# Six local-attention layers on one core: weighted sums in quarter tiles, merged banks, double-buffered weights and a new order; row normalisation moved into the attention before

## The chip, the core and the metric

One core of a Trainium2 chip. The metric is the device time of one launch in microseconds, the median of three runs. All work is in float32, but for a few bfloat16 helpers.

## What is computed

Sixteen sequences of 256 tokens with 128 channels pass through four stages, each on layer-normalised rows and added to its input: a selective scan (Mamba), a mixture of experts, full attention with 16 heads of 8 channels, and a stack of six local layers. The stack is the part that the change is mostly about. Cut to what matters:

```python
for i in range(6):
    s = shift_tokens(x)                    # second half of the channels from the token before
    q, k, v = split(s @ Wqkv[i], 3)        # 16 heads of 64 channels, so 3 x 1024 columns
    q, k = l2norm(q) * qs, l2norm(k) * ks  # then rotary tables
    attn = softmax(8 * q @ k.T over a window of the own 32 tokens and the 32 before)
    x = concat(attn @ v) @ Wo[i] + x
    s = shift_tokens(x)
    n = layernorm(s) * g + b
    x = (a * gelu(gate)) @ W2[i] + b2 + x  # a, gate = split(n @ W1[i] + b1), 341 columns each
```

The stack takes the layer-normalised rows as its `x`, and the rows as they were before that normalisation are added at the very end.

## The kernel before, in words

`X` holds all 4096 rows in SBUF. After full attention (`full_attention`, line 998), `normalise_all` (line 2375) runs alone: VectorE takes the moments of the 32 tiles (line 115), GpSimd the power (line 140), SyncE stores `X` to memory (line 2386), and VectorE normalises in place (line 2395). Then `local_layers` (line 1451) begins.

In `local_layers` an item is one sequence in one layer, 96 in all. Each engine runs a hand-written list of steps, `turn(a, b, c, d)`, once for each new item: `a` is the newest item and `d` the one three items older, so four items are in work at once, and an item goes through four turns. Engines meet through semaphores alone; every engine takes its own list strictly in order, so a step that waits holds up all that stands behind it in its list. The steps, with their lines:

- SyncE (line 1674): `attention_rows` and `ff_rows` copy the shifted rows of a sequence by three DMAs each (lines 1644 to 1646) to `xs` and `xf`; `values_down` (lines 1663, 1664) makes `Vs`, the values moved down by 32 tokens; `load_qkv` (line 1616) loads the projection weights of a layer in two halves, and `load_later` the other weights.
- TensorE (list at line 1884): `turn_x` transposes the shifted rows (1737); `project(0..11)` makes q, k and v in twelve matmuls of 512 columns over the two banks `ps_w` (1756), six for each 128 tokens: two of q, two of k and two of v; `turn_qk` transposes the finished q and k (1766) through the bank `ps_t`; `scores` adds the mask (1780) and makes the scores in 64x32 tiles (1789) in the banks `ps_s`; `turn_probs` transposes the probabilities (1801) into `ps_p`; `weigh(g)` makes the weighted sums (1818) in `ps_o`; `out_proj` (1833) too; `turn_normed` (1844), `gated` (1857) and `ff_out` (1870, 1873) are the feed-forward part in `ps_f`. `T_BANK`, `O_BANK` and `F_BANK` say in which order the uses of a bank follow, and a step waits for the reader of the use before it.
- ScalarE (2039): copies out of PSUM, squares, exponentials, `gelu`; functions of another table cost a table load.
- VectorE (2214): `rotate` (2112, 2114) reads `ps_w`; `sum_squares`; `maxima`, `lower`, `sums`, `invert`, `normalise` are the softmax; `add_attention` (2161) adds the output projection to `X`; `ff_stats` (2169 to 2175) waits for `xf`; `ff_norm` (2183); `multiply` (2195); `add_ff` (2203) ends an item.
- GpSimd (2340): `add`, `clamp`, `refine`, `scale` for q and k (2297 to 2326), and `ff_rstd` (2334), the power for the feed-forward norm.

`weigh(g)` takes four heads: each matmul holds 128 keys by 64 channels as weights and moves 64 columns of `PTz`, in which the half that doesn't belong is zero. ScalarE fills `PTz` by two copies of 64 partitions (1982, 1983). A float32 matmul of this kernel shows as two records, each with a weight load of its own. The list of TensorE before ends a turn with `a.turn_qk(1, 0)`, and from `out_proj` on it reads:

```python
c.out_proj(); a.turn_qk(0, 0); a.project(8); a.project(9); b.turn_probs(0); a.turn_qk(0, 1)
b.scores(1); b.turn_probs(1); a.turn_qk(0, 2); d.ff_out(); a.turn_qk(0, 3); b.weigh(0); a.turn_qk(1, 0)
# next turn
b.project(10); b.turn_qk(1, 1); b.project(11); d.turn_normed()
```

## Time and profile before

| | us |
|---|---|
| median of three runs (lowest, highest) | 4567.06 (4564.09, 4567.58) |
| the profiled execution: its time | 4563.17 |
| its span in the trace | 4561.4 |
| local layers, first to last instruction of the stretch | about 1214 to 4550 |
| full attention | about 770 to 1180 |

Busy shares over the span: TensorE 91%, VectorE 81%, ScalarE 73%, GpSimd 57%. A busy share is no bound by itself: what counts is which wait comes last. The record of a matmul is longer than its distance to the next one, so the pace is read from starts, not from durations. "Idle before" in a row is the time that the engine stood still ahead of the instruction, with what ended it; "issue" means that nothing in the trace was waited for but the instructions themselves.

### The profile page before, as it was taken

Reading aid. Unit: us, or ns where it says so; the run is one execution under the profiler, and the core shown is the slowest. Engines: PE = TensorE matmul, PEld = TensorE weight load, DVE = VectorE, ACT = ScalarE, POOL = GpSimd, SP = SyncE. Lnnn points to the kernel's source line nnn. Section 1 sums busy time; section 2 is a strip of 40 time slices with the busy share of each in tenths; the row PEclk is TensorE's granted clock in tenths of the full one; section 3 lists DMA queues with packets and bytes.
Section 4 is the critical chain, followed back from the end, with each engine's and each line's share of the span. In section 5 each row is a group of like instructions: output and inputs, shape, how many; then the busy total and the mean of one; then the engine's idle time right before and its main releaser. Section 6 shows DMA issues by size and latency. Waiting matters only on the chain. (4 is left out here: it accounts for less than half of the span.)

```text
span 4561.4 us, 146871 instructions
## 1 busy us (share of the span) xinstructions
PE 4151.4 (91%) x58830; PEld 3056.0 (67%) x58830; DVE 3686.5 (81%) x7146; ACT 3310.8 (73%) x6164; POOL 2579.3 (57%) x3075
## 2 busy tenths in 40 slices
PE   6888877899499998999999999999989999999996
PEld 4666655677267776777767777777767777677775
DVE  4999966566488887888878888888878888888884
ACT  5777722455378887888878887788878888788885
POOL 1777733111266665666656666666656666566662
PEclk8999978899799999999999999999999999999997
DMA  1000010433111111211111111111111111111111
GB/s 28 15 15 15 11 23 6 58 56 55 51 51 35 42 34 48 52 34 35 42 48 44 43 35 45 45 43 42 34 47 48 38 35 43 47 35 43 33 39 53
DMA packets 188693, 176.18 MB, mean 39 GB/s; under 512 B 130927, under 2 KB 171128, under 8 KB 177144
## 3 DMA queue, kind: packets, MB, share of 16 engines
q1 hardware_dynamic: 184952, 166.45, 15.6%
q8 instruction: 470, 7.70, 0.7%
q14 instruction: 199, 1.63, 0.1%
q10 hardware_dynamic: 3072, 0.40, 0.1%
HBM read 23.82 MB, written 4.20 MB: 6 GB/s over the span
## 5 line engine op out<-in xcount | busy, mean ns | idle before, releaser
L2297 POOL TENSOR_TENSOR l_qk<-l_qk,l_t 128x512 f32<-128x512 f32 x768 | 973.3, 1273 | 563.2 <-DVE l_t L2114 562.8
L1756 PE MATMUL l_ps_w<-l_Wqkv,l_sT 128*128 128x512 f32 x2304 | 1157.3, 611 | 24.2 <-DVE l_t L2114 11.9
L2326 POOL TENSOR_TENSOR l_qk<-l_qk,l_rn 128x512 f32<-128x512 f32 x768 | 798.6, 1050 | 21.4
L1942 ACT ACTIVATE l_sq<-l_ps_w 128x512 f32<-128x512 f32 x768 | 460.6, 600 | 225.1 <-PE l_ps_w L1756 219.4
L1756 PEld LDWEIGHTS l_ps_w<-l_Wqkv,l_sT 128*128 128x128 f32 x2304 | 394.4, 191 | 254.3 <-issue 188.6
L2099 DVE TENSOR_REDUCE l_n<-l_sq 128x8 f32<-128x512 f32 x768 | 509.4, 674 | 66.7 <-ACT l_sq L1942 50.5
L1766 PE MATMUL l_ps_t<-ident,l_qk 128*128 128x128 f32 x3072 | 471.3, 276 | 10.7 <-POOL l_qk L2326 4.1
L1766 PEld LDWEIGHTS l_ps_t<-ident,l_qk 128*128 128x128 f32 x3072 | 354.8, 141 | 99.8 <-issue 78.1
L1818 PE MATMUL l_ps_o<-l_PTz,l_Vs 128*64 128x64 f32 x6144 | 404.7, 229 | 9.2 <-issue 7.9
L1818 PEld LDWEIGHTS l_ps_o<-l_PTz,l_Vs 128*64 128x64 f32 x6144 | 315.0, 138 | 128.3 <-ACT l_PTz L1983 80.9
L1818 PE MATMUL l_ps_o<-l_PTz,l_V 128*64 128x64 f32 x6144 | 386.9, 223 | 12.1 <-issue 12.1
L1833 PEld LDWEIGHTS l_ps_o<-l_Wo,l_oT 128*128 128x128 f32 x3072 | 357.9, 192 | 45.7 <-issue 45.7
L642 POOL TENSOR_TENSOR m_dBu<-m_Bs,m_du 128x512 f32<-128x512 f32 x256 | 325.5, 1279 | 99.6 <-ACT m_Bs L535 97.0
L1833 PE MATMUL l_ps_o<-l_Wo,l_oT 128*128 128x128 f32 x3072 | 358.6, 275 | 0.1
L1964 ACT COPY l_kT<-l_ps_t 128x512 f32<-128x512 f32 x384 | 224.3, 584 | 172.1 <-PE l_ps_t L1766 164.1
L1962 ACT COPY l_qT<-l_ps_t 128x512 f32<-128x512 f32 x384 | 225.1, 586 | 150.2 <-PE l_ps_t L1766 137.9
L1818 PEld LDWEIGHTS l_ps_o<-l_PTz,l_V 128*64 128x64 f32 x6144 | 317.6, 139 | 10.5 <-issue 10.5
L2112 DVE TENSOR_TENSOR l_qk<-l_ps_w,l_ownq 128x512 f32<-128x512 f32 x384 | 263.6, 686 | 71.7 <-ACT l_sq L1942 69.4
L2138 DVE TENSOR_REDUCE l_den<-l_ps_s 128x8 f32<-128x512 f32 x384 | 263.7, 687 | 68.8 <-ACT l_ps_s L1971 62.0
L577 DVE TENSOR_TENSOR_SCAN m_hs<-m_ps_dA,m_dBu 128x512 f32<-128x512 f32 x256 | 310.7, 1214 | 6.1 <-ACT m_ps_dA L543 6.0
L1789 PE MATMUL l_ps_s<-l_kT,l_qT 64*32 64x64 f32 x24576 | 288.1, 225 | 29.4 <-issue 29.4
L1789 PEld LDWEIGHTS l_ps_s<-l_kT,l_qT 64*32 64x32 f32 x24576 | 280.5, 105 | 43.7 <-issue 33.4
...
## 6 DMA issues: line engine op xcount, KB each, us to landing
l_Vs<-l_V SPq DMA_DIRECT2D x96, 768.0 KB, 5.4
...
l_Wqkv<-in_w_qkv_dram SPq DMA_DIRECT2D x12, 768.0 KB, 4.8
...
```

Source lines behind the costliest of these rows:

```text
L577: nc.vector.tensor_tensor_scan(hs[k % 4][:, :, :].rearrange("p j l -> p (j l)"), ps_dA[k % 2][:, :], dBu[k % RING][:, :, :].rearrange("p j ...
L642: nc.gpsimd.tensor_tensor(dBu[k % RING][:, :, :], Bs[k % RING][:, :, :], du[g][:, :].unsqueeze(1).to_broadcast([P, NS, SEQ]), ALU.mult).th ...
L1756: nc.tensor.matmul(ps_w[j % 2][:, :], sT[:, t * P:t * P + P], Wqkv[:, c * CH:c * CH + CH], start=True, stop=True).then_inc(qkv_made, 1)
L1766: ins = nc.tensor.transpose(ps_t[:, x * P:x * P + P], qk[:, 4 * t + c, x * P:x * P + P], ident[:, :])
L1789: ins = nc.tensor.matmul(ps_s[hf][WIN * c:WIN * c + WIN, c0:c0 + 2 * WIN], qT[s][r:r + D, 4 * G + j, w * WIN:w * WIN + WIN], kT[s][r:r + D ...
L1818: ins = nc.tensor.matmul(ps_o[D * y:D * y + D, c0:c0 + P].rearrange("p (e o q) -> p e o q", e=2, o=2)[:, :, odd, :], (V if odd else Vs)[s] ...
L1833: ins = nc.tensor.matmul(ps_o[:, t * P:t * P + P], oT[:, j, t * P:t * P + P], Wo[:, half_l, j, :].rearrange("p a n -> p (a n)"), start=(j ...
L1942: nc.scalar.activation(sq[c % 2][:, :], ps_w[j % 2][:, :], ACT.Square).then_inc(sq_done, 1)
L2099: nc.vector.tensor_reduce(n2[:, t, HC * c:HC * c + HC], sq[c % 2][:, :].rearrange("p (h e) -> p h e", h=HC), AX_X, ALU.add).then_inc(n2_ma ...
L2138: nc.vector.tensor_reduce(den[g % 2][:, :], ps_s[g % 2][:, :].rearrange("p (h k) -> p h k", h=8), AX_X, ALU.add).then_inc(summed, 1)
L2297: nc.gpsimd.tensor_tensor(qk[:, 4 * t + c, :], qk[:, 4 * t + c, :], t2[c % 2][:, :], ALU.add).then_inc(roped, 1)
L2326: nc.gpsimd.tensor_tensor(v, v, rn[:, t, HC * c:HC * c + HC].unsqueeze(2).to_broadcast([P, HC, D]), ALU.mult).then_inc(scaled, 1)
```

## The change

- `weigh(G)` takes eight heads. A matmul holds 64 keys by 64 channels and moves 32 columns, so the array is cut in four tiles of 64x64; two banks `ps_o` take the two halves of rows. 128 matmuls of an item take the place of 64, in two blocks for four. `PTz` becomes four buffers `PT` without zeros, each filled by one copy of 128 partitions. `ps_p` is gone: the transposed probabilities share `ps_f` with the feed-forward part.
- `Wqkv` has two buffers; the next layer's weights are asked for as one DMA after the turn of item 4 of a layer, ahead of the other weights (`Wo` in eight DMAs for four).
- The lists of all engines are new. In SyncE's, `values_down` now stands behind `ff_rows`, one item later. On VectorE `ff_stats` stands at the start of the next turn and `sums(2)`, `sums(3)`, `invert(2)` at the end of a turn. ScalarE loads a table by hand once a turn for twice.
- `normalise_all` is gone. In full attention, SyncE stores each sequence (`keep`), VectorE takes moments (`moments`, `spread`) and normalises (`norm_rows`) four to six turns behind, and GpSimd takes the power (`inverse`).

Cut to its core:

```diff
-    for b in range(SEQS):
-        stack(b)
+    def keep(b):
+        sp.wait_ge(x_ready, b + 1)
+        need(sp, stored, 16 * b)
+        at = slice(b * TPS, b * TPS + TPS)
+        sp.dma_start(store[:, at, :], X[:, at, :]).then_inc(stored, 16)
+    for b in range(SEQS + 4):
+        if b < SEQS:
+            stack(b)
+        if b >= 4:
+            keep(b - 4)
     sp.wait_ge(stack_in, COPIES * SEQS)
...
+    def inverse(b):
+        pool.wait_ge(var_ready, b + 1)
+        at = slice(b * TPS, b * TPS + TPS)
+        nc.gpsimd.tensor_tensor(scale[:, at], var[:, at], root[:, :], ALU.pow).then_inc(scale_ready, 1)
...
+    for b in range(SEQS + 7):
+        if b < SEQS:
+            parts(b)
+        if b >= 7:
+            inverse(b - 7)
...
+    def moments(b):
+        dve.wait_ge(x_ready, b + 1)
+        for t in range(TPS):
+            nc.vector.bn_stats(stats[:, b * TPS + t, :], X[:, b * TPS + t, :]).then_inc(bn_done, 1)
+    def spread(b):
+        dve.wait_ge(bn_done, TPS * (b + 1))
+        for t in range(b * TPS, b * TPS + TPS):
+            nc.vector.bn_aggr(mv[:, t, :], stats[:, t, :]).then_inc(aggr_done, 1)
+        dve.wait_ge(aggr_done, TPS * (b + 1))
+        nc.vector.tensor_scalar(var[:, b * TPS:b * TPS + TPS], mv[:, b * TPS:b * TPS + TPS, 1], EPS, None, ALU.add).then_inc(var_ready, 1)
+    def norm_rows(b):
+        dve.wait_ge(scale_ready, b + 1)
+        dve.wait_ge(stored, 16 * (b + 1))
+        for t in range(TPS):
+            at = b * TPS + t
+            ins = nc.vector.tensor_scalar(X[:, at, :], X[:, at, :], mv[:, at, 0:1], scale[:, at:at + 1],
+                                          ALU.subtract, ALU.mult)
+        ins.then_inc(x_normed, 1)
...
+            if b >= 4 and h == 5:
+                moments(b - 4)
+            if b >= 4 and h == 7:
+                spread(b - 4)
+            if b >= 6 and h == 13:
+                norm_rows(b - 6)
+    for b in range(SEQS - 4, SEQS):
+        if b >= SEQS - 2:
+            moments(b)
+            spread(b)
+        norm_rows(b)
+    dve.wait_ge(x_normed, SEQS)
...
+        Wqkv = sb("Wqkv", [P, 2, 3 * INNER])
...
-        PTz = [sb(f"PTz{i}", [P, 4, 4, 2, WIN]) for i in range(2)]
+        PT = [sb(f"PT{i}", [P, 4, 4, WIN]) for i in range(GROUPS)]
...
-        T_BANK = ((5, 1), ("x", 0), (6, 1), (7, 1), (0, 0), (1, 0), (2, 0), (3, 0), (4, 0))
-        O_BANK = ((1, 2), (2, 2), (3, 2), ("out", 2), (0, 1))
-        F_BANK = (("normed", 3), ("gated0", 3), ("gated1", 3), ("gated2", 3), ("out", 3))
+        T_BANK = ((4, 1), ("x", 0), (5, 1), (6, 1), (7, 1), (0, 0), (1, 0), (2, 0), (3, 0))
+        O_BANK = ((0, 2), (1, 2), ("out", 2))
+        F_BANK = (("probs0", 2), ("probs1", 2), ("normed", 3), ("probs2", 2), ("probs3", 2), ("gated0", 3), ("gated1", 3), ("gated2", 3), ("out", 3))
...
-    def load_qkv(l, k):
-        need(sp, qkv_made, 12 * SEQS * l - 3 + 3 * k)
-        cols = slice(k * 3 * CH, (k + 1) * 3 * CH)
-        sp.dma_start(Wqkv[:, cols], w_qkv[bass.ds(l, 1), :, cols].rearrange("a c n -> c (a n)")
-                     ).then_inc(wqkv_in[k], 16)
-    def next_qkv(l, b, k):
-        if b % SEQS == SEQS - 1:
-            new = l + (b + 1) // SEQS
-            if not isinstance(new, int) or 0 < new < LAYERS:
-                load_qkv(new, k)
+    def load_qkv(l):
+        need(sp, qkv_made, 12 * SEQS * (l - 1))
+        sp.dma_start(Wqkv[:, bass.ds(l % 2, 1), :].rearrange("p a n -> p (a n)"),
...
         rows = w_o[at, :, :].rearrange("a (m s x d) n -> s x d (a m) n", m=4, s=2, x=2)
         for y in range(2):
             for x in range(2):
-                sp.dma_start(Wo[D * y:D * y + D, h, 4 * x:4 * x + 4, :].rearrange("p a j n -> p (a j) n"),
-                             rows[y, x]).then_inc(later_in, 16)
+                for G in range(2):
+                    j = 4 * G + 2 * x
+                    sp.dma_start(Wo[D * y:D * y + D, h, j:j + 2, :].rearrange("p a j n -> p (a j) n"),
...
-        values_down(i - 2, (k - 2) % 2)
-        next_qkv(l, k - 2, 1)
-        next_qkv(l, k - 1, 0)
         attention_rows(i, (k) % SEQS)
         ff_rows(i - 3, (k - 3) % SEQS)
+        values_down(i - 1, (k - 1) % 2)
...
         if k == 4:
+            load_qkv(1)
             load_later(1)
...
+        def weigh(G):
+            if not live:
+                return
+            pe.wait_ge(pt_ready, GROUPS * n + 2 * G + 2)
+            if G == 0:
                 pe.wait_ge(vs_in[s], SHIFTV * (n // 2 + 1))
-            o_free(g)
-            for x in range(2):
-                for a in range(TPS):
-                    for odd in range(2):
-                        for y in range(2):
-                            j = 2 * x + y
-                            head = 8 * (g // 2) + 2 * j + g % 2
-                            c0 = x * SEQ + a * P
-                            ins = nc.tensor.matmul(
-                                ps_o[D * y:D * y + D, c0:c0 + P].rearrange("p (e o q) -> p e o q", e=2, o=2)[:, :, odd, :],
-                                (V if odd else Vs)[s][:, a, head * D:head * D + D],
-                                PTz[g % 2][:, j, 2 * a + odd, :, :],
-                                start=True, stop=True, skip_group_check=True)
+            o_free(G)
+            for hf in range(2):
+                for x in range(2):
+                    for a in range(TPS):
+                        for odd in range(2):
+                            c0 = ((hf * 2 + x) * TPS + a) * D + odd * WIN
+                            for e in range(2):
+                                r = D * e
+                                for y in range(2):
+                                    head = 8 * G + 4 * x + 2 * y + hf
+                                    ins = nc.tensor.matmul(
+                                        ps_o[e][D * y:D * y + D, c0:c0 + WIN],
+                                        (V if odd else Vs)[s][r:r + D, a, head * D:head * D + D],
+                                        PT[2 * G + hf][r:r + D, 2 * x + y, 2 * a + odd, :],
+                                        start=True, stop=True, skip_group_check=True)
             ins.then_inc(pv_done, 1)
...
         b.project(10)
-        b.turn_qk(1, 1)
+        b.turn_qk(1, 0)
+        c.turn_probs(0)
         b.project(11)
-        d.turn_normed()
         a.turn_x()
-        c.weigh(1)
+        c.turn_probs(1)
         a.project(0)
         a.project(1)
+        b.turn_qk(1, 1)
+        d.turn_normed()
+        c.weigh(0)
+        a.project(2)
+        b.turn_qk(1, 2)
         c.turn_probs(2)
-        b.turn_qk(1, 2)
+        a.project(3)
+        b.scores(0)
+        c.turn_probs(3)
+        b.turn_qk(1, 3)
+        a.project(4)
+        c.weigh(1)
         d.gated(0)
-        a.project(2)
-        c.weigh(2)
-        a.project(3)
-        c.turn_probs(3)
+        a.project(5)
+        a.project(6)
+        a.turn_qk(0, 0)
+        a.project(7)
+        b.scores(1)
+        a.project(8)
         d.gated(1)
-        b.turn_qk(1, 3)
-        b.scores(0)
-        c.weigh(3)
-        a.project(4)
-        a.project(5)
+        a.turn_qk(0, 1)
+        a.project(9)
+        a.turn_qk(0, 2)
         d.gated(2)
-        a.project(6)
-        a.project(7)
         c.out_proj()
-        a.turn_qk(0, 0)
-        a.project(8)
-        a.project(9)
-        b.turn_probs(0)
-        a.turn_qk(0, 1)
-        b.scores(1)
-        b.turn_probs(1)
-        a.turn_qk(0, 2)
+        a.turn_qk(0, 3)
         d.ff_out()
-        a.turn_qk(0, 3)
-        b.weigh(0)
-        a.turn_qk(1, 0)
...
             act.wait_ge(pt_turned, GROUPS * n + g + 1)
-            need(act, pv_done, GROUPS * n + g - 1)
-            src = ps_p[:, :].rearrange("p (b q) -> p b q", b=BLOCKS)
-            dst = PTz[g % 2][:, :, :, :, :].rearrange("p j c e q -> p (j c) e q")
-            nc.scalar.copy(dst[0:D, :, 0, :], src[0:D])
-            nc.scalar.copy(dst[D:P, :, 1, :], src[D:P]).then_inc(pt_ready, 1)
-        def outputs(g):
-            if not live:
-                return
-            act.wait_ge(pv_done, GROUPS * n + g + 1)
-            if g == 0:
+            need(act, pv_done, 2 * (n - 1) + g // 2 + 1)
+            nc.scalar.copy(PT[g][:, :, :, :].rearrange("p j c q -> p (j c q)"), ps_f[:, :]).then_inc(pt_ready, 1)
+        def outputs(G, e):
+            if not live:
+                return
+            act.wait_ge(pv_done, 2 * n + G + 1)
+            if G == 0 and e == 0:
                 need(act, wo_made, n)
-            chunk = 4 * (g % 2) + 2 * (g // 2)
-            nc.scalar.copy(oT[:, chunk:chunk + 2, :], ps_o[:, :].rearrange("p (j q) -> p j q", j=2)
+            dst = oT[:, 4 * G:4 * G + 4, :].rearrange("p m (a e q) -> p m a e q", a=TPS, e=2)
+            nc.scalar.copy(dst[:, :, :, e, :], ps_o[e][:, :].rearrange("p (m a q) -> p m a q", m=4, a=TPS)
                            ).then_inc(ot_ready, 1)
...
+        c.invert(3)
+        d.ff_stats()
+        c.normalise(2)
+        c.normalise(3)
         d.ff_norm()
-        c.maxima(3)
-        c.lower(3)
-        c.sums(2)
-        c.invert(2)
-        c.normalise(2)
-        c.sums(3)
         a.rotate(0, 0)
+        a.sum_squares(0, 0)
         a.rotate(0, 1)
-        c.invert(3)
-        a.sum_squares(0, 0)
-        c.normalise(3)
         a.sum_squares(0, 1)
-        d.multiply(0)
         a.sum_squares(0, 2)
+        a.rotate(0, 2)
         a.sum_squares(0, 3)
-        a.rotate(0, 2)
-        a.rotate(0, 3)
-        d.multiply(1)
         b.maxima(0)
         b.maxima(1)
         b.lower(0)
         b.lower(1)
+        a.rotate(0, 3)
         b.sums(0)
+        b.sums(1)
         b.invert(0)
+        b.invert(1)
         b.normalise(0)
+        b.normalise(1)
         a.rotate(1, 0)
         a.sum_squares(1, 0)
+        d.multiply(0)
+        a.rotate(1, 1)
         a.sum_squares(1, 1)
-        a.rotate(1, 1)
-        b.sums(1)
+        a.sum_squares(1, 2)
+        d.multiply(1)
+        b.maxima(2)
+        a.sum_squares(1, 3)
+        b.maxima(3)
+        a.rotate(1, 2)
+        d.multiply(2)
+        b.lower(2)
         c.add_attention()
-        b.invert(1)
-        d.multiply(2)
-        b.normalise(1)
-        a.sum_squares(1, 2)
-        a.sum_squares(1, 3)
-        a.rotate(1, 2)
+        b.lower(3)
         a.rotate(1, 3)
-        c.ff_stats()
-        b.maxima(2)
         d.add_ff()
-        b.lower(2)
+        b.sums(2)
+        b.sums(3)
+        b.invert(2)
...
         b.refine(1)
         b.scale(1, 0)
         b.scale(1, 1)
+        b.add(1, 2)
         d.ff_rstd()
-        b.add(1, 2)
+        b.add(1, 3)
         b.scale(1, 2)
-        b.add(1, 3)
+        b.scale(1, 3)
         a.add(0, 0)
         a.add(0, 1)
-        b.scale(1, 3)
+        a.add(0, 2)
         a.clamp(0)
-        a.add(0, 2)
         a.refine(0)
+        a.scale(0, 0)
         a.add(0, 3)
-        a.scale(0, 0)
+        a.scale(0, 1)
+        a.scale(0, 2)
         a.add(1, 0)
-        a.scale(0, 1)
+        a.clamp(1)
         a.add(1, 1)
-        a.scale(0, 2)
         a.scale(0, 3)
-        a.clamp(1)
```

## Rows read from the trace of the kernel before

**Rows 1.** Windows view, local layers (stretch; length, busy, per engine; clock; DMA share; GB/s)

```profile
1214.00:4550.00 3336.00, 3165.11 (x51264) 2326.65 (x51264) 2789.20 (x5395) 2633.42 (x4710) 2067.82 (x2599) 0.98 0.17 41
```

**Rows 2.** Timeline of VectorE, line 2203, once an item (start, length, what)

```profile
1718.36 0.41 DVE L2203 TENSOR_TENSOR X<-X,l_ps_f 128x256 f32<-128x256 f32 x1
...
1796.81 0.41 DVE L2203 TENSOR_TENSOR X<-X,l_ps_f 128x256 f32<-128x256 f32 x1
...
1830.20 0.41 DVE L2203 TENSOR_TENSOR X<-X,l_ps_f 128x256 f32<-128x256 f32 x1
...
2263.36 0.41 DVE L2203 TENSOR_TENSOR X<-X,l_ps_f 128x256 f32<-128x256 f32 x1
...
2339.75 0.41 DVE L2203 TENSOR_TENSOR X<-X,l_ps_f 128x256 f32<-128x256 f32 x1
```

**Rows 3.** Timeline of TensorE, parts of one turn

```profile
1842.39 0.41 PE L1780 MATMUL l_ps_s<-l_maskb,l_identb 64*32 64x512 bf16 x8
1842.61 1.46 PE L1789 MATMUL l_ps_s<-l_kT,l_qT 64*32 64x64 f32 x128
1844.00 0.34 PE L1818 MATMUL l_ps_o<-l_PTz,l_Vs 128*64 128x64 f32 x4
...
1845.08 1.98 PE L1756 MATMUL l_ps_w<-l_Wqkv,l_sT 128*128 128x512 f32 x4
...
1853.05 0.60 PE L1766 MATMUL l_ps_t<-ident,l_qk 128*128 128x128 f32 x4
1853.49 1.88 PE L1756 MATMUL l_ps_w<-l_Wqkv,l_sT 128*128 128x512 f32 x4
...
1865.34 0.38 PE L1844 MATMUL l_ps_f<-ident,l_xn 128*128 128x128 f32 x2
```

**Rows 4.** Timeline of VectorE in the same turn

```profile
1854.23 0.41 DVE L2161 TENSOR_TENSOR X<-X,l_ps_o 128x256 f32<-128x256 f32 x1
...
1861.70 0.49 DVE L2169 BATCH_NORM_STATS2 l_stats<-l_xf 128x6 f32<-128x128 f32 x2 [2.43 <-DMA l_xf<-X]
...
1864.22 0.94 DVE L2183 TENSOR_SCALAR l_xn<-l_xf,l_mv,l_rstd 128x128 f32<-128x128 f32 x2
```

**Rows 5.** Timeline of TensorE, selective scan, 128 weight and 64 moving columns

```profile
208.34 1.00 PE L504 MATMUL m_ps_m<-m_Wo,m_yT 128*128 128x64 f32 x8
```

**Rows 6.** Waits of TensorE, local layers (total us, times, longest us)

```profile
PE l_ps_f L1844 <- DVE l_xn L2183: 42.9, 66, 6.7
PE l_ps_s L1789 <- issue: 29.4, 27, 3.1
```

**Rows 7.** Windows view around two waits for instructions (columns as rows 1)

```profile
2833.00:2836.00 3.00, 0.16 (x15) 0.00 (x0) 1.45 (x3) 0.23 (x1) 2.24 (x6) 1.00 0.37 117
2836.00:2839.50 3.50, 3.28 (x18) 3.05 (x18) 0.00 (x0) 0.97 (x2) 0.77 (x1) 0.55 0.15 32
...
3722.00:3725.50 3.50, 1.20 (x108) 1.05 (x98) 2.51 (x5) 1.25 (x4) 2.21 (x7) 1.00 0.10 21
3725.50:3729.00 3.50, 3.50 (x43) 3.22 (x41) 2.00 (x8) 1.92 (x4) 2.36 (x4) 1.00 0.04 9
```

**Rows 8.** Timeline of SyncE's queue at the first change of layer

```profile
1744.03 0.38 SPq L1616 DMA_DIRECT2D l_Wqkv<-in_w_qkv_dram  x1
...
1750.26 0.67 SPq L1644 DMA_DIRECT2D l_xf<-X  x1
```

**Rows 9.** Timeline of VectorE between attention and local layers

```profile
1178.44 0.42 DVE L1169 TENSOR_TENSOR X<-X,a_bo 128x256 f32<-128x256 f32 x1
...
1203.72 8.80 DVE L2395 TENSOR_SCALAR X<-X,n_mean,n_rstd  x32 [13.45 <-DMA store<-X]
```

**Rows 10.** Timeline of SyncE's queue, first transfer of the local layers

```profile
1213.45 0.71 SPq L1644 DMA_DIRECT2D l_xs<-X  x1
```

**Rows 11.** Groups by line, TensorE in attention (busy us, mean ns | idle before)

```profile
L1349 PE MATMUL a_ps_s<-a_ks,a_qs 72*128 72x256 bf16 x512 | 143.7, 283 | 32.9 <-DMA a_ks<-a_ks 31.5 <-DVE a_nmax L1136 1.0
```

**Rows 12.** The page's DMA issues (KB each, us to landing)

```profile
l_Wqkv<-in_w_qkv_dram SPq DMA_DIRECT2D x12, 768.0 KB, 4.8
```

127 lines of the change are left out of this document (52 added, 75 removed).

## The prediction

> **What bounds the kernel now.** I read the windows by stage first, then the ends of items, the waits of TensorE and one turn in detail. In the local layers TensorE is busy 3165 of 3336 us, VectorE 2789, ScalarE 2633, GpSimd 2068 [rows 1]. Items end 33.32 us apart inside a layer ((2263.36 - 1830.20) / 13), but the two turns at a change of layer take 78.45 us, 11.8 more than two such turns; with the next change (76.39, 9.8 more) the mean is 10.8 [rows 2]. The other waits of TensorE are few: the normed rows 42.9 us, instructions 29.4 us at the scores [rows 6].
>
> So TensorE looks like the bound. But look at what paces a turn. Call T the end of `out_proj`, where the next step of TensorE starts (1853.05); `turn_normed` starts at 1865.34, 12.29 us later [rows 3]. Between them, beside TensorE's own work, runs a chain: VectorE adds the attention (1854.23), SyncE shifts the rows, `ff_stats` starts at 1861.70 after 2.43 us of standing still, `ff_norm` at 1864.22, and 1.12 later TensorE has the rows [rows 4]. Add to stats is 7.47 us, all but 0.41 of it DMA. TensorE's steps between T and `turn_normed` filled nearly all of this time, so the wait hardly shows. A turn is therefore the chain plus what TensorE does from `turn_normed` to the next T: 33.32 - 12.29 = 21.0 us.
>
> **The order.** This is the term that decides. The new list of TensorE has fewer steps between T and `turn_normed`: `scores(1)` (1844.00 - 1842.39 = 1.6 us), `weigh(0)` (1845.08 - 1844.00 = 1.08) and three of six `turn_qk` (0.44 each, 1853.49 - 1853.05) go to the other side, and `turn_x` (two of such transposes, 0.22) comes in [rows 3]. 12.29 - 1.6 - 1.1 - 1.3 + 0.2 = 8.5; the turn shown also had half a microsecond of waiting for instructions and some tenths at its changes of tile shape there, so TensorE needs about 7.6 us to reach `turn_normed`.
>
> The chain shortens little. VectorE now has little left to do when `out_proj` ends, so the add can start about 0.2 us after T (1.18 before); the DMAs stay, 7.47; from stats to norm two `normalise` (0.6 each) replace `maxima`, `add_ff` and `lower`, 2.3 for 2.52; the norm and the handing over 1.1 [rows 4]. Sum 11.0 us. TensorE would arrive after 7.6 and stand still for 3.4 us in every turn. The moves of ScalarE, GpSimd and the softmax steps of VectorE I cost at nothing: by their lists they come in before TensorE asks, within some tenths. If that cover failed, the wait would be a few tenths a turn. Behind the waiting `ff_stats` stand `normalise(2)`, `normalise(3)` and the new item's first `rotate`; TensorE asks for them only behind `turn_normed` and `weigh(0)`, so their delay adds nothing to the 11.0. `ff_rstd` now holds up `add(1, 3)` and `scale(1, 2)`, `scale(1, 3)` on GpSimd; TensorE asks for them after `weigh(0)` and later, and GpSimd is the idlest engine [rows 1].
>
> **The weighted sums.** Before: 4 blocks of 1.08 us for 32 records, of which about 0.15 is the change back to full tiles; so 29 ns a record, two tiles at once. Half as many columns move per matmul, but the weights stay 64 columns wide. Nothing before shows a 64x64 tile. Nearest row: with 128 weight columns and only 64 moving ones, eight records take 1.00 us, less the last one's 0.22 to 0.28, or 0.10 to 0.11 each [rows 5], twice what the moving columns would need by the pace of `weigh`. So loading bounds there, and 64 columns would take half, 0.055, whatever moves. With four tiles in parallel that is 14.5 ns a record, 1.9 + 0.15 a block of 128, 4.0 us an item for 4.3. Low bound: the pace of the 64x32 tiles in `scores`, 128 records in 1.39 us, so 3.1 us an item [rows 3]. High bound: halves of rows loading one after the other, 29 ns, so 7.8 us. I take 4.0, since it comes from a row bound by loading.
>
> The Trainium skill, "TensorE: Matmul & The Clock Gate", section "LDWEIGHTS (loading the stationary operand)", says that a load costs by columns, whatever the rows; the trace agrees. "TensorEngine Tiling (Array Packing)", section "Theoretical Speedup", has up to twofold from each small dimension, by which a block would halve and an item gain about 2 us; that is case C below.
>
> **The turn after.** From `turn_normed` to T: 21.0 + 1.6 + 1.3 - 0.2, and two new blocks in place of three old ones (4.0 - 3.2), gives 24.5 us. Plus the chain 11.0: 35.5 us. Two terms lie on top. The item issues 256 more instructions for TensorE, nearly all densely; now such waits cost 29.4 us at the scores, 0.3 an item [rows 6]; I add 0.2 a turn (0 to 0.6). And a stand of 3.4 us may lower the granted clock: after a wait of about 3 us (busy 0.16 of 3.0) it was 0.55 over 3.5 us (1.2 GHz for most of it, 2.4 before), after one of 2.3 us (busy 1.20 of 3.5) it stayed 1.00 [rows 7]. A full fall costs 3.5 x 0.45 = 1.6 us of TensorE's work; it may come in no turn or in each. I take 0.7. So 36.4 us, 3.1 more than 33.32; bounds 35.5 and 37.7.
>
> **The rest.** (1) Layer changes: SyncE held the shifted rows back until the last projections (1744.03) and sent `xf` only at 1750.26 [rows 8]; with two buffers it waits for nothing there. -54 us for five changes, at most -59. The 1.5 MB and eight small loads go out a turn and more ahead; SyncE's queue is busy perhaps 9 us then, and the next rows are wanted 20 us later, so nothing. (2) `normalise_all`: from 1178.86 to 1213.45 are 34.6 us [rows 9, 10]. Left behind the last add: five pairs of `norm_rows` (0.55 each, 8.80 / 32 a tile), two rounds of moments and power (2 each), and some 2.4 for closing and opening the blocks: 9.2. The added 1.8 us of VectorE per sequence lies in gaps: TensorE's idle time at the scores is 31.5 us for DMA and 1.0 for VectorE [rows 11]; I take 3 us (0 to 10). -22 us. (3) Start: `project(0)` waits for one load of 1536 KB; 768 KB took 4.8 [rows 12], and the tables queue behind it: +5. (4) ScalarE drops four half-height copies and two table loads an item: nothing, it isn't last anywhere.
>
> **Sum.** 92 turns (95 distances less three of draining) of +3.1: +285. With -54, -22 and +5: +214. The profiled execution took 4563.17 us, so 4777 on its basis; the median of the runs is 3.9 above it. I forecast 4780.
>
> **The rivals.**
> - A. The wait at `turn_normed` doesn't grow, since something else in the lists delays TensorE anyway, or the rows come sooner. For it: the wait hides behind work now, and VectorE only needs some 32 us a turn. Against: the 7.47 us are DMA and the same three lines. The turn would be 33.32 - 0.3: -28 - 71, so about 4465. This is the case on the other side; it decides once the chain after T is under about 9.4 us.
> - B. Row halves load in turn: 3.8 us more in the stretch that nothing hides, so 40.2 a turn and about 5130. Against: `scores` already overlaps eight tiles.
> - C. Tiles run at the pace of `scores` or better and the clock holds: 24.5 - 0.9 + 11.0, less what instruction waits lose in the idle gap, 33.7 to 34.6; at 33.8, 4567 + 44 - 71 = 4540. Break-even is a turn of 34.1.
> - D. The change doesn't do what it says: the layer changes keep their waits, +54 on the forecast, about 4834. Nothing in the lists speaks for it.
>
> **Chances.** Forecast with its bounds 0.62 (4690 to 4910), A 0.10, B 0.10, C 0.15, D 0.03. The range that leaves out about 2 in 10 runs from 4530 to 4930; the forecast's own range is 4690 to 4910. What a measurement here can tell from no change is about 0.2%, 9 us. A and most of C are faster: 0.20; the rest of C and the low end of the forecast within 9 us: 0.04; slower 0.76.
>
> **What would show it.** Right: a wait of TensorE for line 2183's successor near 3.4 us in each turn, items 36 us apart, the add within 0.3 us of `out_proj`'s end, 7.5 us from there to `ff_stats`, weigh blocks near 2 us, no extra at the changes of layer, about 9 us from the last attention add to the first local DMA. Wrong: items under 34 us apart (order), blocks near 1.2 or 3.9 us (tiles), a clock of 0.98 as now in spite of the waits (then 0.7 a turn too much), or the add waiting on VectorE, which would lengthen the chain beyond 11.0.

## The result, and the profile after

The changed kernel takes 5186.84 us (median of five runs, 5172.14 to 5201.35); the kernel before 4567.06. The ratio is 1.136, 95% interval 1.134 to 1.138: 620 us slower, where I forecast 213 us and a range up to 4930. The profiled execution took 5172.14 us, its span is 5170.3, 608.9 longer than that of before.

The windows view over the local layers, first (columns as in [rows 1]):

```profile
1205.00:5160.00 3955.00, 3486.97 (x63546) 2538.61 (x63546) 2855.53 (x5379) 2213.37 (x4127) 2058.51 (x2592) 0.89 0.14 35
```

The stretch is 619 us longer than in [rows 1]. VectorE and GpSimd are busy about as long as before, ScalarE less, and TensorE is busy for 322 us more, though the changed block of sums is no longer than the old one. The reason stands in the clock column: 0.89 on average, where it was 0.98. The clock record of the trace has it at half, 1.2 GHz, for 905 us of this stretch (92 before), in 99 pieces, about one a turn. Over the 92 turns that follow the first T and still take in a new item, it is 806 us in 92 pieces (38 before, in 7).

The waits of TensorE (who waited, for whom: us, times, longest):

```profile
PE l_ps_f L1897 <- DVE l_xn L2228: 390.7, 96, 8.4
PE l_ps_s L1840 <- issue: 29.6, 36, 1.4
```

The 42.9 us before the normed rows of [rows 6] have become 390.7, on average 4.07 in each of 96 turns. One turn on TensorE's timeline (the old [rows 3] answer to it; `turn_qk` is line 1817 now, `turn_normed` 1897, the sums 1871):

```profile
2302.03 0.60 PE L1817 MATMUL l_ps_t<-ident,l_qk 128*128 128x128 f32 x4
...
2309.29 0.60 PE L1817 MATMUL l_ps_t<-ident,l_qk 128*128 128x128 f32 x4
2313.84 0.44 PE L1897 MATMUL l_ps_f<-ident,l_xn 128*128 128x128 f32 x2 [3.95 <-DVE l_xn L2228]
2314.20 0.32 PE L1871 MATMUL l_ps_o<-l_PT,l_Vs 64*64 64x32 f32 x8
2314.34 0.30 PE L1871 MATMUL l_ps_o<-l_PT,l_V 64*64 64x32 f32 x8
...
2315.14 0.44 PE L1871 MATMUL l_ps_o<-l_PT,l_V 64*64 64x32 f32 x8
2315.36 0.44 PE L1871 MATMUL l_ps_o<-l_PT,l_Vs 64*64 64x32 f32 x8
...
2317.22 2.07 PE L1806 MATMUL l_ps_w<-l_Wqkv,l_sT 128*128 128x512 f32 x2
...
2343.28 0.60 PE L1817 MATMUL l_ps_t<-ident,l_qk 128*128 128x128 f32 x4
```

T is 2302.03. TensorE has done its steps at 2309.9 and stands still for 3.95 us; `turn_normed` starts 11.81 us after T. Eight records of quarter tiles then take 0.14 to 0.12 us, and from 2315.14 on 0.21. The next T is 2343.28, 29.4 us after `turn_normed`. Over all turns: median 11.81 from T to `turn_normed` and 28.71 from there to the next T, mean period 40.5. The clock in the same turn:

```profile
2310.30:2313.70 3.40, 0.00 (x0) 0.00 (x0) 3.37 (x7) 0.71 (x2) 2.96 (x4) 1.00 0.76 189
2314.90:2318.30 3.40, 3.40 (x98) 2.82 (x91) 2.46 (x5) 0.59 (x1) 2.54 (x2) 0.51 0.07 17
2318.30:2321.60 3.30, 3.30 (x11) 2.20 (x10) 1.64 (x3) 1.75 (x3) 0.00 (x0) 0.50 0.00 0
2321.60:2325.00 3.40, 3.40 (x147) 2.60 (x146) 1.98 (x4) 1.56 (x4) 1.60 (x2) 0.98 0.02 5
```

TensorE does nothing from 2310.3 to 2313.7; from 2314.9 to 2321.6 the clock is 0.50, and all that it does there takes about twice its time: eight records of sums 0.21 us for 0.12, and so the projection and the two steps of transposes. VectorE and GpSimd in the same turn ([rows 4] answer to it):

```profile
2302.23 0.42 DVE L2206 TENSOR_TENSOR X<-X,l_ps_o 128x256 f32<-128x256 f32 x1 [1.01 <-PE l_ps_o L1886]
...
2309.58 0.49 DVE L2214 BATCH_NORM_STATS2 l_stats<-l_xf 128x6 f32<-128x128 f32 x2 [3.37 <-DMA l_xf<-X]
...
2310.57 1.29 DVE L2197 TENSOR_TENSOR l_E<-l_ps_s,l_den 128x512 f32<-128x512 f32 x2
2311.78 2.00 DVE L2228 TENSOR_SCALAR l_xn<-l_xf,l_mv,l_rstd 128x128 f32<-128x128 f32 x2
```

GpSimd's timeline beside it:

```profile
2310.74 0.72 POOL L2379 TENSOR_TENSOR l_rstd<-l_var,l_half 128x2 f32<-128x2 f32 x1 [5.01 <-DVE l_var L2220]
2311.44 1.26 POOL L2342 TENSOR_TENSOR l_qk<-l_qk,l_t 128x512 f32<-128x512 f32 x1
2312.66 2.05 POOL L2371 TENSOR_TENSOR l_qk<-l_qk,l_rn 128x512 f32<-128x512 f32 x2
```

The add comes 0.20 us after T, the stats 7.35 later, the norm 2.20 after them. All this is as forecast. But the two instructions of `ff_norm` take 2.00 us in place of the 0.94 of [rows 4], and beside them GpSimd works without a pause (2311.44 to 2314.71).

Changes of layer and stage ends. VectorE's timeline of `add_ff`, once an item, over the two turns of the first change of layer (the same two as the first of [rows 2]):

```profile
1774.05 0.41 DVE L2248 TENSOR_TENSOR X<-X,l_ps_f 128x256 f32<-128x256 f32 x1
...
1814.68 0.41 DVE L2248 TENSOR_TENSOR X<-X,l_ps_f 128x256 f32<-128x256 f32 x1
...
1857.06 0.41 DVE L2248 TENSOR_TENSOR X<-X,l_ps_f 128x256 f32<-128x256 f32 x1
```

The last add of attention and SyncE's first local transfer, on the same timeline view ([rows 9, 10] answer to them):

```profile
1178.72 0.43 DVE L1192 TENSOR_TENSOR X<-X,a_bo 128x256 f32<-128x256 f32 x1
...
1186.89 0.71 SPq L1695 DMA_DIRECT2D l_xs<-X  x1
```

The two turns take 83.0 us, 2 more than two mean ones; over the five changes it is 1.2 us more, so little is left of the 10.8. Between the stages, from the start of the add to the transfer, lie 8.2 us, for 35.0 before.

### The profile page after: what moved, and what is told of

Its sections match the earlier page's. It is cut to its first block and busy times, and to the rows that moved or that the text cites. A ratio compares the mean times of both kernels' runs of the same rounds, so it can differ in the third digit from the quotient of the medians.

```text
span 5170.3 us, 170542 instructions
## 1 busy us (share of the span) xinstructions
PE 4477.3 (87%) x71118; PEld 3269.7 (63%) x71118; DVE 3763.2 (73%) x7187; ACT 2893.4 (56%) x5585; POOL 2576.0 (50%) x3088
## 3 DMA queue, kind: packets, MB, share of 16 engines
q10 hardware_dynamic: 3072, 0.40, 0.1%
## 5 line engine op out<-in xcount | busy, mean ns | idle before, releaser
L1806 PE MATMUL l_ps_w<-l_Wqkv,l_sT 128*128 128x512 f32 x2304 | 1315.6, 669 | 18.1 <-DVE l_t L2159 9.4
L1817 PEld LDWEIGHTS l_ps_t<-ident,l_qk 128*128 128x128 f32 x3072 | 404.5, 152 | 349.8 <-issue 325.3
L1871 PE MATMUL l_ps_o<-l_PT,l_V 64*64 64x32 f32 x12288 | 506.7, 253 | 6.2 <-issue 5.9
L1871 PE MATMUL l_ps_o<-l_PT,l_Vs 64*64 64x32 f32 x12288 | 506.0, 253 | 1.7 <-ACT l_PT L2029 0.9
L1871 PEld LDWEIGHTS l_ps_o<-l_PT,l_Vs 64*64 64x64 f32 x12288 | 426.9, 174 | 101.9 <-ACT l_PT L2029 72.8
L1871 PEld LDWEIGHTS l_ps_o<-l_PT,l_V 64*64 64x64 f32 x12288 | 435.4, 176 | 8.4 <-issue 7.8
L2038 ACT COPY l_oT<-l_ps_o 128x512 f32<-128x512 f32 x384 | 226.0, 589 | 372.6 <-PE l_ps_o L1871 372.6
L1897 PE MATMUL l_ps_f<-ident,l_xn 128*128 128x128 f32 x192 | 59.8, 410 | 390.7 <-DVE l_xn L2228 390.7
L2379 POOL TENSOR_TENSOR l_rstd<-l_var,l_half 128x2 f32<-128x2 f32 x96 | 69.1, 720 | 523.2 <-DVE l_var L2220 523.2
L1910 PE MATMUL l_ps_f<-l_xnT,l_W 128*128 128x256 f32 (+1 forms) x1152 | 311.8, 394 | 8.2 <-DVE l_hT L2240 5.8
```

The costliest lines, as they stand in the source:

```text
L1806: nc.tensor.matmul(ps_w[j % 2][:, :], sT[:, t * P:t * P + P], Wqkv[:, half_l, c * CH:c * CH + CH].rearrange("p a n -> p (a n)"), start=Tru ...
L1817: ins = nc.tensor.transpose(ps_t[:, x * P:x * P + P], qk[:, 4 * t + c, x * P:x * P + P], ident[:, :])
L1871: ins = nc.tensor.matmul(ps_o[e][D * y:D * y + D, c0:c0 + WIN], (V if odd else Vs)[s][r:r + D, a, head * D:head * D + D], PT[2 * G + hf][r ...
L1910: ins = nc.tensor.matmul(ps_f[0:rows, x * SEQ:x * SEQ + SEQ], W1[:, half_l, c0:c0 + rows].rearrange("p a n -> p (a n)"), xnT[:, :], start= ...
```

## Experiments

All ratios are against the kernel before, run beside them on the same chip (medians 4561 to 4567 us).

**1. Filling the wait with work.** The last `turn_qk` ahead of the wait issues its transposes nine times, into the same bank:

```diff
-                        for x in range(4):
+                        for x in range(36 if (t, c) == (1, 1) else 4):
+                            x = x % 4
```

> The changed kernel with 32 more transposes an item (the last qk tile of the wait turned again, about 3.5 us of TensorE, into the same bank), in the place where TensorE stands still for 4.07 us. It computes the same. Theory (it is the lowered clock after the standing still that costs most): the chain of 11.8 us from the end of out_proj to turn_normed stays, the low clock (905 us of the local layers) nearly goes, the rest of the turn falls from 28.65 to about 25 us, and the kernel with more work is faster: about 4850 us. Rival (the clock falls for another reason, such as the many small tiles of weigh): rest of the turn stays at 28.65, total 5190. Rival (the filler only lengthens a turn): 5190 plus 92 x 3.5, 5500.

4891.2 us, ratio 1.072 (1.070 to 1.074): 296 us faster than the changed kernel, with 32 transposes more in each item. The windows view of the local layers, then TensorE's wait at `turn_normed`:

```profile
1205.00:4850.00 3645.00, 3485.67 (x66590) 2635.47 (x66590) 2849.10 (x5377) 2186.08 (x4123) 2059.55 (x2591) 0.99 0.15 38
```

```profile
PE l_ps_f L1898 <- DVE l_xn L2229: 56.9, 95, 6.1
```

TensorE issues 3072 records more and is busy for as long as in the changed kernel, the clock is 0.99 (68 us low), the wait 0.6 us a turn. From T to `turn_normed` it is still 11.83 us, the rest of the turn 25.5. So the standing still itself costs nothing here, since the chain sets that time; what it does to the clock afterwards costs 3.2 us a turn (28.7 - 25.5). The theory was right; at 4891 for 4850 it came close.

**2 to 4. A shorter wait.** In experiment 2 `weigh(0)` goes ahead of `turn_normed`; in 3 GpSimd's power goes behind its other three steps; 4 has both and VectorE's `normalise(2)`, `normalise(3)` ahead of `ff_stats`:

```diff
-                    d.turn_normed()
                     c.weigh(0)
+                    d.turn_normed()
...
-                    d.ff_rstd()
                     b.add(1, 3)
                     b.scale(1, 2)
                     b.scale(1, 3)
+                    d.ff_rstd()
...
-                    d.ff_stats()
                     c.normalise(2)
                     c.normalise(3)
+                    d.ff_stats()
```

> The changed kernel with weigh(0) of TensorE ahead of turn_normed instead of behind it; nothing else is moved. TensorE arrives 2.1 us later, so the wait falls from 4.07 to about 2.0 us. Chain theory: from the end of out_proj to turn_normed stays 11.8 us, the rest falls by 2.1 us at least: 5190 - 92 x 2.1 = about 4990 if the clock still falls after a wait of 2 us, about 4680 if it holds (then 3.5 us a turn more come back). Rival (TensorE's own work bounds the turn, the wait hides nothing): no change, 5190.

> The changed kernel with GpSimd's power for the feed-forward norm behind add(1, 3), scale(1, 2), scale(1, 3) instead of ahead of them, so that GpSimd stands still while VectorE does ff_norm. Theory (VectorE's two norm instructions take 1.0 us each because a GpSimd instruction runs beside them; without one they take 0.25): the two take 0.5 instead of 2.0 us, the chain falls from 11.8 to about 10.3, the turn from 40.6 to about 39.1, total about 5050. Rival (they are slow for another reason): 5190. Rival (the power comes late behind the other three): chain longer, above 5190.

> The changed kernel with both moves (weigh(0) ahead of turn_normed; GpSimd's power behind its other three steps) and VectorE's normalise(2) and normalise(3) ahead of ff_stats. Chain theory: add to stats 7.4, stats to power 1.7, norm 0.5, so from the end of out_proj to turn_normed about 9.9 us, TensorE arrives after 9.8, no wait, the clock stays high: turn 9.9 + 28.65 - 2.1 - 3.6 = 32.9, total about 4480, under the kernel before. Rival (TensorE or VectorE bounds elsewhere in the new lists): turn over 35, total over 4680.

| kernel | us | ratio (95%) | wait a turn | low clock | T to `turn_normed` | rest of turn |
|---|---|---|---|---|---|---|
| changed | 5186.8 | 1.136 (1.134, 1.138) | 4.07 | 905 | 11.8 | 28.7 |
| e3 | 4955.0 | 1.085 (1.083, 1.087) | 2.7 | 591 | 10.4 | 27.9 |
| e2 | 4904.2 | 1.075 (1.073, 1.078) | 2.0 | 457 | 11.8 | 25.6 |
| e1 | 4891.2 | 1.072 (1.070, 1.074) | 0.7 | 68 | 11.8 | 25.5 |
| e4 | 4669.7 | 1.022 (1.020, 1.025) | 0.4 | 109 | 10.3 | 24.9 |

(Means over the turns; all standing still ahead of `turn_normed` is in the wait; low clock in us of the pieces that begin in the local layers. The ends of the stretch, where the pipeline fills and drains, are in it; over the 92 turns that take in a new item the column reads 806, 532, 413, 20 and 65.) The chain theory holds in 2: the time from T stays, 2.1 us of work go under it. The clock still falls in nearly every turn, but for 3.4 us in most, which I had expected as all or nothing; so the time lies between the two that I gave. In 3 the norm is what was expected, and more came back than its 1.4 us a turn (4955 for the 5050 expected), since the shorter wait also costs less clock. VectorE's timeline of e3 at the norm:

```profile
2335.12 0.60 DVE L2228 TENSOR_SCALAR l_xn<-l_xf,l_mv,l_rstd 128x128 f32<-128x128 f32 x2
```

The same two instructions take 0.60 us when GpSimd stands still beside them, 2.00 when it doesn't. So it is throughout: the median of one is 0.34 us over all 192 of e3, none of which has GpSimd beside it, and 1.04 over the 188 of the changed kernel that have. Experiment 4 has no wait worth naming at `turn_normed`, and still 25 us in the rest, where 23 were expected. So the chain theory missed its size: something else costs 2 us a turn. The rival (another bound, a turn over 35 us) had the turn, 35.2 us. TensorE's largest waits in e4:

```profile
PE l_ps_s L1840 <- issue: 76.7, 71, 2.5
PE l_ps_w L1806 <- DVE l_t L2159: 73.9, 98, 4.5
...
PE l_ps_o L1871 <- issue: 20.7, 39, 1.8
```

Instructions: 97 us at scores and sums. And VectorE's `rotate`, which stands behind `ff_norm` in its list: 74.

**5. The rotate**, on the kernel of e4: VectorE's list, then TensorE's.

```diff
-                    d.ff_norm()
                     a.rotate(0, 0)
+                    d.ff_norm()
...
+                    b.turn_qk(1, 2)
                     d.turn_normed()
                     a.project(2)
-                    b.turn_qk(1, 2)
```

> The kernel of e4 (median 4670) with rotate(0, 0) of VectorE ahead of ff_norm, and turn_qk(1, 2) of TensorE, with ScalarE's copy of it, ahead of turn_normed. In e4 TensorE still waits 73.9 us at the projections for VectorE's rotate. Theory (that wait stands behind ff_norm in VectorE's list and nothing else takes its place): about 4600. Rival (what is won is lost again to waits for instructions, 107 us at scores and weigh in e4, or the norm comes later behind rotate): within 20 us of 4670.

4658.1 us, 1.021 (1.019, 1.022); 12 us for the 70 expected. The wait for `rotate` is gone, but 0.99 us a turn stand before `turn_normed` again: the norm comes later, and GpSimd's `add(0, 0)`, set free by that same rotate, runs beside it and slows it. The rival was right.

**6 and 9. The sums in the form before**, in the order of e4 (6) and in that of the change (9), the lists kept; with them come ScalarE's two half-height copies a group and two buffers of `PT` for four:

```diff
-                                        for e in range(2):
-                                            r = D * e
-                                            for y in range(2):
...
-                                                    ps_o[e][D * y:D * y + D, c0:c0 + WIN],
-                                                    (V if odd else Vs)[s][r:r + D, a, head * D:head * D + D],
-                                                    PT[2 * G + hf][r:r + D, 2 * x + y, 2 * a + odd, :],
+                                        for y in range(2):
...
+                                                ps_o[hf][D * y:D * y + D, c0:c0 + P].rearrange("p (e o q) -> p e o q", e=2, o=2)[:, :, odd, :],
+                                                (V if odd else Vs)[s][:, a, head * D:head * D + D],
+                                                PT[hf][:, 2 * x + y, 2 * a + odd, :, :],
```

> The kernel of e4 (median 4670) with the weighted sums as in the kernel before: 64 columns moved against 128 rows of weights, 64 matmuls an item for 128, PTz with zeros filled by two half copies; all lists as in e4. If the quarter tiles gain what a block measures (about 0.4 us an item of TensorE) and cost nothing else: 38 us slower, 4710. If the 256 more instructions of an item cost waits for instructions (107 us in e4, 29 at the scores in the kernel before): these fall by some 70 us, and the kernel is faster, about 4640. Rival: ScalarE's second copies delay weigh, over 4710.

> The changed kernel with only its weighted sums put back to the form before (64 columns moved, PTz with zeros, 256 fewer instructions an item); order as changed. In the order of e4 this was worth 112 us. Theory (what the quarter tiles cost is waiting for instructions, and the changed order hides most of that in TensorE's wait of 4 us, where the sum of such waits is only 40 us): from 5190 to 5130 to 5190. Rival (the quarter tiles themselves are slower in place): again 110 us, about 5080.

Experiment 6: 4557.4 us, 0.999 (0.998, 1.000), 112 us faster than e4, where I expected 30. Experiment 9: 4957.4, 1.087 (1.085, 1.089), 229 us faster than the change, four times what I expected at most. First 6, the windows view of the local layers and TensorE's waits:

```profile
1205.00:4519.00 3314.00, 3133.81 (x51214) 2280.54 (x51215) 2713.29 (x5372) 2402.60 (x4506) 2054.02 (x2591) 0.99 0.16 41
```

```profile
PE l_ps_w L1806 <- DVE l_t L2161: 80.0, 100, 4.8
...
PE l_ps_s L1840 <- issue: 34.7, 38, 3.5
```

The shortest turns are alike with both forms (a tenth of them under 33.6 us in e4, 33.5 in e6), but the mean is 35.2 against 34.0: the quarter tiles save no work, and the turns vary more. A block of 64 old records takes as long as one of 128 quarter ones. Of the 1.15 us a turn, waits for instructions make 0.7 (97 us at scores and sums fall to 36; with the small ones, 111 to 40), and the clock 0.3 (over the 92 turns 65 us low against 3, at half speed). What else e6 wins at the norm (37 us of waiting fall to 11), it loses again on ScalarE's second copies (2 us grow to 36). The windows view of e4 shows how it falls, in a turn with little waiting:

```profile
2350.70:2354.10 3.40, 2.35 (x127) 2.00 (x119) 2.39 (x9) 1.75 (x4) 0.80 (x2) 1.00 0.78 193
2354.10:2357.50 3.40, 3.40 (x11) 2.26 (x12) 3.07 (x6) 1.40 (x3) 2.46 (x2) 0.50 0.12 27
2357.50:2360.90 3.40, 3.40 (x147) 2.50 (x146) 2.43 (x5) 1.79 (x4) 1.60 (x2) 1.00 0.03 6
```

From 2350.7 to 2354.1 TensorE did a block of quarter tiles and stood still for about 1.05 us (0.30 and 0.76), then the clock was 0.50. Of the 20 falls between the first and the last T of e4, 18 came behind less than 2 us of standing still in the 3.4 us ahead of them, 15 of these with 0.8 to 1.3 us and a block of quarter tiles beside it. The kernels with the old form show no such fall: over all traces, stretches of 3.4 us at full clock with 1.0 to 1.5 us of standing still ended in a fall in 58 of 74 cases with a block of quarter tiles in them, in none of 15 with the old form and in none of 257 without sums. And 9, one turn on TensorE's timeline, then the windows view (the local layers, and three stretches of that turn):

```profile
2334.86 0.44 PE L1895 MATMUL l_ps_f<-ident,l_xn 128*128 128x128 f32 x2 [3.68 <-DVE l_xn L2230]
2335.23 0.34 PE L1869 MATMUL l_ps_o<-l_PT,l_Vs 128*64 128x64 f32 x4
...
2336.19 0.44 PE L1869 MATMUL l_ps_o<-l_PT,l_V 128*64 128x64 f32 x4
...
2338.27 1.66 PE L1806 MATMUL l_ps_w<-l_Wqkv,l_sT 128*128 128x512 f32 x2
```

```profile
1205.00:4920.00 3715.00, 3275.68 (x51231) 2411.01 (x51230) 2845.12 (x5380) 2413.98 (x4507) 2055.25 (x2591) 0.94 0.15 36
...
2334.60:2338.00 3.40, 3.13 (x64) 2.97 (x66) 3.40 (x7) 0.56 (x1) 2.53 (x4) 0.70 0.09 20
2338.00:2341.40 3.40, 3.40 (x19) 1.91 (x16) 1.19 (x3) 2.02 (x4) 1.13 (x1) 0.80 0.00 0
2341.40:2344.80 3.40, 3.40 (x147) 2.60 (x146) 3.12 (x6) 2.65 (x6) 1.61 (x2) 1.00 0.03 7
```

The wait is still 3.8 us a turn, and the clock falls 99 times, as in the change. But it is back sooner: of the low pieces 76 last 3.4 us and 22 last 6.8, where in the change 54 last 10.2 and 41 last 6.8. In all 420 us for 905; over the 92 turns, counted alike, 375 for 806. So behind nearly the same wait, with the other form of sums, TensorE gets its clock back some 4.7 us earlier on average. My theory for 9 (the waits for instructions are hidden, so little changes) fell: they are, and the clock is what changes.

**7 and 8. The parts that should help, alone.** 7 is the kernel before with two buffers of `Wqkv`, 8 has the rows normalised inside attention as well; order and sums as before.

```diff
-        Wqkv = sb("Wqkv", [P, 3 * INNER])
+        Wqkv = sb("Wqkv", [P, 2, 3 * INNER])
...
-                    need(sp, qkv_made, 12 * SEQS * l - 3 + 3 * k)
+                    need(sp, qkv_made, 12 * SEQS * (l - 1))
...
-                    next_qkv(l, k - 2, 1)
-                    next_qkv(l, k - 1, 0)
...
                         if k == 4:
+                            load_qkv(l + 1, 0)
+                            load_qkv(l + 1, 1)
                             load_later(l + 1)
```

> The kernel before with two buffers of projection weights alone, the next layer's asked for after item 4 ahead of the other weights; order, tiles and normalisation as before. Theory of the prediction: the five changes of layer lose their 10.8 us each, 54 us faster, 4510. Rival (the 1.5 MB after item 4 now holds up the shifted rows behind it in SyncE's queue, some 2 to 5 us in each of five layers): 4520 to 4540. Rival (the changes wait for something else): no change, 4563.

> The kernel of e7 with the rows normalised inside full attention as in the changed kernel; local layers in the order and tiles of the kernel before. Theory of the prediction: 22 us less than e7 (25 of them between the stages, 3 given back inside attention), so about 4490. Rival (the added steps of VectorE delay attention's softmax by 10 us): 4500. With both, this should be the fastest kernel if the new order is what costs.

7: 4517.5 us, 0.990 (0.988, 0.991), 45.6 less than before (54 expected). 8: 4497.3, 0.985 (0.984, 0.987), 20.2 less than 7 (22 expected). That is the fastest kernel of all here, 66 us under the kernel before and 690 under the change, of which it has these two parts and no other.

**10. Projection behind the short steps**, on the kernel of e6:

```diff
                     d.turn_normed()
-                    a.project(2)
                     b.turn_qk(1, 2)
                     c.turn_probs(2)
+                    a.project(2)
```

> The kernel of e6 (median 4557) with project(2) of TensorE behind turn_qk(1, 2) and turn_probs(2), and ScalarE's copies in the same order. TensorE waited 80.0 us there for VectorE's rotate(0, 0) and 35.8 us for ScalarE's PT. Theory (both waits are only the order of short steps): these waits fall by some 80 us, about 4480, as fast as e8 or faster. Rival (the new order has no slack there, since the chain returns as the wait of turn_normed or the work of TensorE bounds the turn): 4530 or more.

4565.9 us, 1.001 (1.000, 1.003), nothing won. Three of TensorE's waits:

```profile
PE l_ps_f L1852 <- ACT l_PT L2032: 36.1, 96, 1.4
PE l_ps_w L1806 <- DVE l_t L2161: 34.2, 99, 2.4
PE l_ps_f L1852 <- ACT l_xnT L2051: 30.0, 95, 0.7
```

46 us less before the projection, 29 more where `turn_probs(2)`, which now comes sooner, waits until ScalarE has copied the normed rows out of the shared bank. The rival was right. A tenth of the turns are under 33.5 us, as in 6, and the mean is 34.1; the order of before, in 8, has 33.3 in the mean.

**11 to 13. What the quarter tiles do to the clock.** 11: `turn_qk(1, 2)` and `project(2)` stand directly behind the wait, `weigh(0)` only then. 12 and 13: `weigh(0)` ahead of `turn_normed` and issued twice, in quarter tiles (12) and in the form before (13).

```diff
                     d.turn_normed()
-                    c.weigh(0)
-                    a.project(2)
                     b.turn_qk(1, 2)
+                    a.project(2)
+                    c.weigh(0)
...
-                        for hf in range(2):
+                        for hf in (0, 1, 0, 1)[:4 if G == 0 else 2]:
```

> The changed kernel, where TensorE does turn_qk(1, 2) and project(2) directly behind turn_normed, and weigh(0) in quarter tiles only then (ScalarE's steps in the same order). The wait of about 4 us stays. Theory (a block of quarter tiles right behind the wait keeps the clock low longer; e9 has 420 us of low clock, the changed kernel 905): low clock down to 400 to 600 us, total 5190 less half of the difference, about 5000. Rival (the place does not matter, quarter tiles cost wherever they stand): 900 us low, about 5190.

> The changed kernel with weigh(0) ahead of turn_normed and all its matmuls issued twice, so that 4 us of quarter tiles stand where TensorE stood still. It computes the same. If quarter tiles hold the clock like other work: the low clock falls under 110 us as with the filler of transposes (e1: 68 us), turn about 35.5 us, total about 4700. If they count like standing still: low clock 450 us or more as in e2, total 4880 or more.

> The kernel of e9 (weighted sums in the form before) with weigh(0) ahead of turn_normed and its matmuls issued twice, 4 us again. Both theories expect the clock to hold here: low clock under 100 us, total about 4650. The difference to e12 then is what the form of the tiles does: 50 to 100 us if only waits for instructions are dearer, 200 us or more if quarter tiles let the clock fall.

11: 5176.9 us, 1.134 (1.132, 1.136), as good as no gain; low clock 778 us. Of its low pieces 38 now last 3.4 us, but 52 still 10.2. So moving the block 2.6 us back helps in some turns only, and the rival was nearly right. 12: 5064.2, 1.109 (1.107, 1.112). 13: 4729.8, 1.036 (1.034, 1.037). I expected 4650 for 13 and took a difference of 200 us or more as the sign that quarter tiles let the clock fall. It is 334 us, but waits for instructions are in it too. TensorE's largest wait in 12, the windows view of 12, and that of 13:

```profile
PE l_ps_o L1871 <- issue: 224.3, 124, 3.6
```

```profile
1205.00:5018.00 3813.00, 3496.93 (x75788) 2602.13 (x75789) 2851.42 (x5372) 2192.39 (x4122) 2055.10 (x2591) 0.94 0.15 36
```

```profile
1205.00:4692.00 3487.00, 3310.46 (x57362) 2459.98 (x57361) 2831.97 (x5381) 2404.12 (x4508) 2056.06 (x2591) 0.99 0.16 39
```

In 12 TensorE waits 224 us for instructions within the sums, up to 3.6 us at once; in 13 for 1.1 us. That makes TensorE itself late: T to `turn_normed` is 14.6 us in 12, 11.9 in 13, which is 258 of the 334 us over 95 turns. The clock is low for 427 us in 12 and 41 in 13. In 12 each fall came behind some standing still (2.1 us on average, against 2.8 in the change), so 12 does not separate what the waits for instructions did to the clock from what the tiles did.

The low stretches themselves separate them. Two windows views, of the changed kernel and of e9, each a stretch at half clock in which TensorE never stood still, then the stretch behind it:

```profile
1703.90:1707.30 3.40, 3.40 (x94) 2.82 (x91) 1.71 (x3) 0.59 (x1) 1.96 (x2) 0.50 0.05 10
1707.30:1710.70 3.40, 3.40 (x11) 2.26 (x10) 1.68 (x3) 1.77 (x3) 0.00 (x0) 0.50 0.00 0
```

```profile
1837.60:1841.00 3.40, 3.40 (x65) 3.37 (x64) 3.19 (x6) 0.56 (x1) 2.53 (x3) 0.50 0.09 21
1841.00:1844.40 3.40, 3.40 (x52) 1.99 (x51) 1.43 (x3) 2.63 (x5) 0.54 (x1) 0.99 0.00 0
```

In the first TensorE did quarter tiles for 2.45 us and then a projection, and the clock stayed at 0.50; in the second it did the old form for 3.37 us, and the clock came back. I counted the low pieces of all traces in stretches of 3.4 us, and of these the ones with less than 0.1 us of standing still: with quarter tiles for at least half of them, 186 of 194 were followed by more low clock (69 of 69 in the change, 60 of 62 in 11); with the old form for as long, none of 84 (75 of them in e9); without any sums, none of 297. By the records no wait of any kind is in these stretches, so it is the tiles, and not waits for instructions, that keep a low clock low; the 8 exceptions (5 of them in 12) stay unexplained. Quarter tiles don't bring a fall by themselves: of the 784 stretches at full clock with a block of quarter tiles and no standing still, none ended in one.

## Why the prediction was wrong

The forecast of a turn was 36.4 us, the mean measured one is 40.5: 4.1 us over 95 turns are 387 of the 395 us by which the sum missed the profiled execution.

- **The order and the chain: right.** TensorE reaches `turn_normed` 7.9 us after T (7.6 forecast), the add comes after 0.20 (0.2), add to stats 7.35 (7.47), stats to norm 2.20 (2.3). A wait of 3.4 was forecast, 4.07 measured.
- **The last link: too short.** "The norm and the handing over 1.1": 2.06. I took the price from [rows 4] and counted `ff_rstd`'s delay for GpSimd as free, but did not ask what GpSimd would do beside the norm. e3 shows it: 0.60 us for the two instructions with GpSimd idle, 2.00 with it busy. +0.8 us a turn on the chain as a whole. The Trainium skill, "GPSIMD Engine Reference", section "1. Specifications", names contention on the SBUF interfaces that GpSimd shares with VectorE, for VectorE's instructions in a mode with two ports or with two inputs in SBUF. The trace agrees that these instructions are slowed, and it shows the price; it doesn't show in which mode they ran.
- **The clock: the step that failed.** I took 0.7 us a turn, between nothing and a full fall of 1.6. Measured: 3.2 (28.7 against 25.5 in e1). Both halves were off. It fell in every turn, not in some; and a fall lasted 6.8 or 10.2 us, not 3.5. The 3.5 came from [rows 7], one fall behind which whole-array work came at once; here a block of quarter tiles stood there, and e9 shows that this doubles the low time. The 3.2 are net: 806 us low over 92 turns are 8.8 us a turn, 4.4 us of work at half speed. Not all of it comes back in e1, where waits for instructions grow (68 us for 40); the rest of the difference no run separates. The Trainium skill's page "TensorE: Matmul & The Clock Gate", section "HAM oscillation — how this bites in real kernels", describes a loop that waits once a round and starts each round at the low clock. The trace agrees with it, 92 falls in the 92 turns; by that rule alone the term would have been a full fall, 1.6, each turn.
- **The tiles: the size of the block right, its side effects not.** Quarter tiles take 14.6 ns a record, 14.5 forecast; a block is 2.0 us, 4.0 an item. Rival B gave 5130, near the result, but by a mechanism that did not happen. The twofold of the Trainium skill, "TensorEngine Tiling (Array Packing)", section "Theoretical Speedup", did not come. Four tiles of 64x64 at 14.6 ns and two of 128x64 at 29.6 are 58 and 59 ns a load of 64 columns, whether 64 or 128 rows are loaded and 32 or 64 columns moved; with the 100 to 110 ns for 128 columns of [rows 5], the pace goes with the columns of weights. That the rows don't count, the rows of before didn't show; these runs do. What I had not priced is what 256 more instructions cost once the waits that hide them are gone: 0.7 us a turn (e4 against e6), 0.2 forecast. In the change itself, with its wait, all such waits are 40 us, less than the 65 of the kernel before (29 at the scores, which [rows 6] shows, 20 at the sums and 16 elsewhere).
- **The rest of the turn** in e1, without the falls: 25.5, by the sum 24.7. 0.8 more: waits for instructions are 0.7 in e1 for the 0.2 forecast, the last 0.3 are small waits and what is left of the low clock. A tenth of its turns are at 24.4 or less.
- **Layer changes**: -45.6 (e7) for -54. **Rows**: -20.2 (e8) for -22; 7.7 us from the end of the last add to the first transfer, 9.2 forecast. **Start**: the first T is 3.7 us later than in e8, 5 forecast. These stand.

So 4.1 = 0.8 (chain) + 2.5 (clock: 3.2 for 0.7) + 0.8 (instructions and small waits).

That the quarter tiles keep the clock low is shown by e9 against the change and by the low stretches without any wait (69 of 69 in the change, none of 75 in e9); e11 fits, since there they stand a little later in the same low stretches. Why they do it is open: no run or trace here shows what the chip counts.
